# Four banks each for turns and first products, and a warm-up, in one stage of a graph network

### Which function is being tuned?

```python
msg = node_feats[src] + edge_feats
agg_mean = segment_sum(msg, dst) / maximum(deg, 1.0)[:, None]
h = (1.0 + eps[0]) * node_feats + agg_mean
h = relu(_batchnorm(h @ W1 + b1, gamma1, beta1))   # W1: 64 x 128, statistics over all 50,000 nodes
h = relu(_batchnorm(h @ W2 + b2, gamma2, beta2))   # W2: 128 x 64
```

### What does the change do?

Turns and products get four banks each, used alternately by even and odd groups, and their waits look back one group further. TensorE issues the turn of group g and then the product of group g-1. Ahead of the first group TensorE waits for two mixed groups and runs the 24 warm-up products. The class `Turn` is used in `mix_nodes` alone.

```diff
 class Turn:
-        self.ps = [s.ps(f"{name}{i}", [P, 512]) for i in range(2)]
+        self.ps = [s.ps(f"{name}{i}", [P, 512]) for i in range(4)]
...
     def turn(self, t, g, s, x):
-        if past(g, 1):
-            wait_apart(t, self.kept, 2 * g, self.passed)
+        if past(g, 2):
+            wait_apart(t, self.kept, 2 * g - 2, self.passed)
         for j in range(J):
-            last = self.nc.tensor.transpose(self.ps[j // 4][0:D, ...], x[0:Q, j * D:(j + 1) * D], self.k.ident[0:Q, 0:Q])
+            last = self.nc.tensor.transpose(self.ps[2 * (s % 2) + j // 4][0:D, ...], x[0:Q, j * D:(j + 1) * D], self.k.ident[0:Q, 0:Q])
...
     def keep(self, act, g, s):
-            self.nc.scalar.copy(self.sb[...], self.ps[h][0:D, 0:H * Q]).then_inc(self.kept, 1)
+            self.nc.scalar.copy(self.sb[...], self.ps[2 * (s % 2) + h][0:D, 0:H * Q]).then_inc(self.kept, 1)
...
 def mix_nodes(nc, k, table, mean_tab, z_t):
-        ps_z = [s.ps(f"z{i}", [P, 512]) for i in range(2)]
+        ps_z = [s.ps(f"z{i}", [P, 512]) for i in range(4)]
...
                 def product(t, g, s):
                     for h in range(2):
                         t.wait_ge(tn.kept, 2 * g + h + 1)
-                        if past(g, 1):
-                            t.wait_ge(counted, 2 * g + h - 1)
-                        nc.tensor.matmul(ps_z[h][:, 0:H * Q], k.w1[:, :], ...)
+                        if past(g, 2):
+                            t.wait_ge(counted, 2 * g + h - 3)
+                        nc.tensor.matmul(ps_z[2 * (s % 2) + h][:, 0:H * Q], k.w1[:, :], ...)
 
                 def group(g, s):
+                    back(turn, t, g, s, 0)
                     back(product, t, g, s, 1)
-                    back(turn, t, g, s, 0)
+                t.wait_ge(mixed, 2)
+                warm_up(nc, k, ps_z[3])
                 by_group(t, group, 1)
...
-                    back(lambda dve, g, s: statistics(nc, dve, g, ps_z, made, counted, stats, P), dve, g, s, 2)
+                    back(lambda dve, g, s: statistics(nc, dve, g, ps_z[2 * (s % 2):2 * (s % 2) + 2], made, counted, stats, P), dve, g, s, 2)
```

More of the change, by code:

```diff
@@ L1109, in turn @@
     def turn(self, t, g, s, x):
-        if past(g, 1):
-            wait_apart(t, self.kept, 2 * g, self.passed)
+        if past(g, 2):
+            wait_apart(t, self.kept, 2 * g - 2, self.passed)
         for j in range(J):
-            last = self.nc.tensor.transpose(self.ps[j // 4][0:D, (j % 4) * Q:(j % 4 + 1) * Q], x[0:Q, j * D:(j + 1) * D], self.k.ident[0:Q, 0:Q])
+            last = self.nc.tensor.transpose(self.ps[2 * (s % 2) + j // 4][0:D, (j % 4) * Q:(j % 4 + 1) * Q], x[0:Q, j * D:(j + 1) * D], self.k.ident[0:Q, 0:Q])
             if j % 4 == 3:
@@ L1119, in keep @@
             act.wait_ge(self.turned, 2 * g + h + 1)
-            self.nc.scalar.copy(self.sb[:, s % self.slots, h * H * Q:(h + 1) * H * Q], self.ps[h][0:D, 0:H * Q]).then_inc(self.kept, 1)
+            self.nc.scalar.copy(self.sb[:, s % self.slots, h * H * Q:(h + 1) * H * Q], self.ps[2 * (s % 2) + h][0:D, 0:H * Q]).then_inc(self.kept, 1)
 class PairTurn:
@@ L1229, in product @@
                         t.wait_ge(tn.kept, 2 * g + h + 1)
-                        if past(g, 1):
-                            t.wait_ge(counted, 2 * g + h - 1)
-                        nc.tensor.matmul(ps_z[h][:, 0:H * Q], k.w1[:, :], tn.sb[:, s % 2, h * H * Q:(h + 1) * H * Q], start=True, stop=True).then_inc(made, 1)
+                        if past(g, 2):
+                            t.wait_ge(counted, 2 * g + h - 3)
+                        nc.tensor.matmul(ps_z[2 * (s % 2) + h][:, 0:H * Q], k.w1[:, :], tn.sb[:, s % 2, h * H * Q:(h + 1) * H * Q], start=True, stop=True).then_inc(made, 1)
                 def group(g, s):
+                    back(turn, t, g, s, 0)
                     back(product, t, g, s, 1)
-                    back(turn, t, g, s, 0)
+                t.wait_ge(mixed, 2)
+                warm_up(nc, k, ps_z[3])
                 by_group(t, group, 1)
```

### Where does the old version spend its time?

How to read it: one execution, slowest core, us unless ns; L and a number is a source line. 1 busy time by engine, 2 the same in 40 slices (tenths; PEclk the granted TensorE clock), 3 DMA queues, 4 the chain that set the end, 5 groups by cost and what they waited for, 6 DMA issues and landing times. The chain is left out here.

```text
span 3793.0 us, 56822 instructions
## 1 busy us (share of the span) xinstructions
PE 3050.7 (80%) x14641; PEld 2272.2 (60%) x14641; DVE 2354.4 (62%) x4934; ACT 1173.2 (31%) x3754; POOL 1833.9 (48%) x1771
## 2 busy tenths in 40 slices
PE   6660332688888998978839999998999997999988
PEld 1120000355554443346629889887989886988987
DVE  9880996555553334678834664873564685466476
ACT  0000220122222223447714444332444332444433
POOL 1000775688800000047737777606777732777760
PEclk9775555566565558978855995995896798599598
DMA  0000444222204443569922972852693574298275
GB/s 18 19 19 20 132 141 145 28 46 46 49 32 141 140 132 98 139 187 321 322 80 66 302 256 71 268 214 85 200 305 120 180 254 177 57 302 273 66 214 161
DMA packets 318026, 552.41 MB, mean 146 GB/s; under 512 B 89149, under 2 KB 89467, under 8 KB 317675
## 3 DMA queue, kind: packets, MB, share of 16 engines
q1 hardware_dynamic: 228203, 471.37, 37.7%
q0 software_dynamic: 78400, 52.30, 7.4%
q10 hardware_dynamic: 11200, 25.91, 2.6%
HBM read 267.80 MB, written 281.55 MB: 145 GB/s over the span
## 5 line engine op out<-in xcount | busy, mean ns | idle before, releaser
L778 POOL DMA_INDIRECT layer_msg<-m_tab,kept_other x1176 | 1119.9, 952 | 653.8 <-issue 308.6
L753 PE MATMUL layer_ps_ring<-layer_msg,layer_oh 128*128 x7140 | 1116.1, 329 | 104.6 <-issue 52.0
L753 PEld LDWEIGHTS layer_ps_ring<-layer_msg,layer_oh 128*128 128x128 f32 x7140 | 1095.5, 244 | 163.5 <-issue 158.9
L731 DVE TENSOR_TENSOR layer_oh<-layer_ps_lanes,kept_match 128x1024 f32<-128x1024 f32 x450 | 550.2, 1224 | 673.1 <-PE layer_ps_ring L753 672.4
L763 ACT ACTIVATE layer_mean<-layer_ps_ring,kept_inv 128x64 f32<-128x64 f32 x2400 | 523.3, 329 | 1165.8 <-PE layer_ps_ring L753 1161.4
L337 POOL DMA_INDIRECT sorted<-early_pay,early_spot x196 | 204.9, 1045 | 663.1 <-POOLq L93 603.6
L337 POOL DMA_INDIRECT sorted<-attr_attr,early_spot x196 | 193.4, 987 | 430.5 <-POOLq L93 371.1
L778 POOL DMA_INDIRECT msg_own<-h_tab,early_other x196 | 304.3, 1552 | 105.9 <-issue 58.9
L753 PE MATMUL edges_ps_ring<-msg_own,edges_oh 128*128 x1190 | 234.2, 382 | 83.2 <-DVE edges_oh L731 34.6
L753 PEld LDWEIGHTS edges_ps_ring<-msg_own,edges_oh 128*128 128x128 f32 x1190 | 223.9, 291 | 101.8 <-issue 101.8
L763 ACT ACTIVATE edges_mean<-edges_ps_ring,kept_inv 128x64 f32<-128x64 f32 x400 | 87.2, 329 | 428.9 <-PE edges_ps_ring L753 428.9
(11 more groups left out here) (252 smaller groups left out, 4126.6 us busy)
## 6 DMA issues: line engine op xcount, KB each, us to landing
layer_y<-y_tab SPq DMA_DIRECT2D x200, 256.0 KB, 4.6
m_tab<-layer_m SPq DMA_DIRECT2D x100, 512.0 KB
layer_turned_in<-t_tab SPq DMA_DIRECT2D x150, 256.0 KB, 4.4
y_tab<-layer_y SPq DMA_DIRECT2D x150, 256.0 KB, 3.0
z_tab<-layer_mean SPq DMA_DIRECT2D x150, 256.0 KB, 3.8
layer_z<-z_tab SPq DMA_DIRECT2D x150, 256.0 KB
m_tab<-fin_m SPq DMA_DIRECT2D x50, 512.0 KB, 4.0
t_tab<-layer_rows_t SPq DMA_DIRECT2D x100, 256.0 KB, 2.9
```

Of the source, the lines that this page charges most:

```text
L731: self.nc.vector.tensor_tensor(self.oh[:, at % 3], self.lanes[:, 0:P].unsqueeze(1).to_broadcast([P, 8, P]), self.k.match[:, d, 8 * n:8 * n ...
L753: add = self.nc.tensor.matmul(self.ring[:, bass.ds(place, D)], self.oh[:, hot % 3, q, :], msg[:, bass.ds(chunk, D)], start=False, stop=Tru ...
L778: self.nc.gpsimd.indirect_dma_start(out=to(q), out_offset=None, in_=table, in_offset=bass.IndirectOffsetOnAxis(ap=index(q), axis=0), **({" ...
```

### How long did it take before?

| what | us |
|---|---|
| time, median of 3 runs | 3794.57 |
| the profiled execution's own time | 3794.96 |
| its span in the profile | 3793.0 |
| first turn of `mix_nodes` starts at | 1166.44 |
| last statistics of `mix_nodes` end at | 1438.96 |
| first warm-up product of `second_product` starts at | 1450.20 |

### Did it help?

The edit saved 3.0% of the run time.

The kernel takes 3678.86 us (median of 4, 3673.7 to 3683.92) against 3791.15 us before (median of 4): ratio 0.9704, 95% interval 0.9677 to 0.973. The forecast was 3685 us in 3668 to 3740.

A forecast was written before the change was run, and what follows sets the result against it. The prediction took the mix stage as bound by TensorE at half clock. Fifty groups, each 2.4 us shorter, save 120 us; less 8 to 9 us of warm-up, net 110 us: 3685 us, range 3668 to 3740.

The forecast's parts named there:

- the larger term: Mix stage: behind the warm-up TensorE's clock holds at full, halving its time a group to about 2.5 us.
- The hand-over at half clock: Mix stage, between product and turn: about 0.4 us a group lost; removing it alone saves 15 to 20 us.
- The friction: Mix stage: TensorE 2.5, VectorE 2.1 and transfers 2.6 us a group hinder each other, so a group takes 3.0 us.
- the forecast of 110: Net gain in us: 120 us saved over the mix stage's 50 groups, less the warm-up's delay.
- The warm-up's delay: Start of the mix stage: waiting for two mixed groups and warming up delays the first turn by 8 to 9 us.
- Nothing given back: Rest of the kernel: it gives back nothing of the net gain of 110 us.
- The way to the other side: Mix stage: clock stays at or returns to half; saving and warm-up nearly cancel, or 3803 us if the hand-over stays; no separate chance.

### Why was the prediction right, and where a step was not?

**The main cause.** The granted clock of TensorE in the mix stage went from 0.50 to 1.00. A group is 1,000 nodes: its turn (eight transposes) and its product (four entries of matmul). With the warm-up alone put into the kernel before (its wait for two mixed groups and its 24 products), the period of a group fell from 5.43 to 3.22 us and the kernel took 3691.01 us, ratio 0.9707 (0.9681 to 0.9734), against 0.9704 for the whole change. The wait alone, without the 24 products, left it at 3794.68 us and half clock, ratio 1.0004 (0.9989 to 1.0019). The prediction said that the clock is the larger term and that it would hold behind the warm-up; it did, through all 50 groups of every profiled execution with a warm-up, and even with the old order, where TensorE is busy in only 45.4 of 50 us.

The page "TensorE: Matmul & The Clock Gate" of the Trainium skill, section "What's actually happening", says that the throttled state is the default and that activity releases it. The warm-up agrees (0.50 before it, 1.00 behind it). The kernel before does not: TensorE was busy in all of 50 us and stayed at 0.50 for the whole stage of 272 us. Here the measurement decides.

**The hand-over at half clock: wrong.** The prediction read about 0.4 us of hand-over (time lost between product and turn) out of the 5.43 us and valued its removal at 15 to 20 us by itself. It is not a wait. With the new order and the four banks but without the warm-up, an execution at half clock has product to turn 3.63 us and turn to product 1.81 us, to 0.01 us what they were before. Entries of the product start 0.83 us apart at half clock and 0.42 us apart at full clock, so 0.3 us of the 3.63 us goes by between the product and the turn with no wait in the profile, and 0.2 us of it is still there at full clock (1.87 less 4 x 0.42). I call it TensorE's own changing over; what it consists of no run shows. The stage before was a TensorE without waits at half clock.

**The order was worth its sum for another reason.** Once the clock is full, ScalarE's copy of a turn no longer hides (a half took 0.57 us before and after): with the old order each product sits 0.31 us until it is done. Turning a group ahead removes that. Period 3.22 to 2.84 us, 18.8 us by the traces, 16 us in the medians of the same chip (3691.01 and 3674.95 us). It was invisible in the profile before, since at half clock the turn of the second half hid the copy of the first. There the copy ends at 1309.41, ahead of the product's start at 1309.56:

```profile
1308.84 0.57 ACT L1120 COPY mix_turn_sb<-mix_ps_turn 64x500 f32<-64x500 f32 x1 [4.03 <-PE mix_ps_turn L1113]
```

**The banks: nothing for the period.** The prediction did not part them from the order. With two banks each and the rest of the change the period is 2.85 us and the kernel took 3674.95 us, ratio 0.9659 (0.9631 to 0.9686); with four banks, on another chip, 0.9693 (0.967 to 0.9716). With four banks and the old order the 0.31 us wait stays. The page "TensorE: Matmul & The Clock Gate" of the Trainium skill, section "HAM oscillation — how this bites in real kernels", reports of one of its kernels that double-buffering PSUM gave no further gain. The traces here agree to about 1 us: from TensorE's first start in the stage to its aggregation (the step of VectorE that ends it) it took 151.3 us with two banks and 149.8 and 150.3 us with four, and 0.75 us of that is one idle, ahead of the second turn. Whether two banks would still let the clock rise without a warm-up was not run.

**The friction: wrong, and luckily so.** The prediction took 3.0 us a group for TensorE at 2.5 us with VectorE and transfers near it. Measured 2.84 us, all of it TensorE: 1.68 us of product, some 0.86 of transposes (sixteen took 1.87 us, 0.107 us apart), 0.3 of changing over. VectorE was busy for 35.7 of 50 us and the transfers at 0.86, and neither was waited for. So the 2.5 us was too low, because it had the changing over struck out, and the 0.5 us of friction between engines was not there at all. The two errors nearly cancel, which is luck: the 3.0 us came near the measured 2.84 us for a reason that did not hold. What is left is 50 x 0.16 = 8 us, most of the 12 us by which the stage gained more than the forecast of 110 (121.9).

**The warm-up's delay: right in size.** The prediction had the first turn 8 to 9 us later. It started at 1174.37 instead of 1166.44 us, 7.9 us later, 7.04 us of it the 24 products. The net cost to the stage is smaller, since the transposes behind a warm-up run at full clock (the first sixteen 1.80 us instead of 3.39). From TensorE's first start to the aggregation the stage took 149.8 us with the products and 144.3 us in an execution at full clock without them: 5.5 us.

**Nothing given back: not quite.** The span gained 6.9 us less than the stage, 1.6 us of it in the next stage. The remaining 5.3 us, in the stages behind, were not followed up.

**The way to the other side** was that the clock stays at half because this mix of work had never raised it. Behind the warm-up that did not happen in any of 21 executions. With the new order and four banks but no warm-up it happened in 5 of 16: those took 3792 to 3809 us, no faster than before, so the 15 to 20 us that the prediction counted as saved in this case was not there. Nor would 15 to 20 us saved and 8 to 9 us paid nearly cancel, as the prediction has it: some 6 to 12 us would be left.

**What the prediction did not have.** It gave the clock to the warm-up and to nothing else. In the other 11 of the 16 executions without a warm-up the clock rose all the same, and they took 3663.92 to 3687.96 us. So the new order and the banks together can bring the clock by themselves, though not each time.

### What carries over to other kernels?

Read the granted clock of a stage before its waits: a stage whose TensorE is busy all the time at 0.50 may have its largest gain in the clock. Here a short dense burst in front was worth 109 us (3800.35 to 3691.01, medians on one chip) and the reordering behind it 16 us. After that look again, since work of other engines that was hidden at half clock (here a copy of 0.57 us) comes onto the path at full clock, and that is when the order pays. Extra buffers had nothing to give to the period here, since no row showed a wait for the old ones.

### What was not expected of the hardware?

The clock of one and the same stream can come out either way and then stay. Sixteen transposes after some 11 us of rest and the product behind them ran at 0.50 for the whole stage in one profiled execution, and in two others the clock rose to 1.00, at the end of the transposes or in the first product behind them, and stayed there for the whole stage. Of 16 executions without warm-up, with the turn a group ahead and four banks, 11 rose; of 47 with the product ahead of the next turn and two banks (35 of before and 12 with the wait alone) none did, though TensorE has no longer gaps there by the trace. The first stream starts with sixteen transposes, the second with eight and then a product, and the sixteen run without a gap only with four banks. Whether order, banks or both give the clock its chance, and why the steady stream behind never raised it later, is open. With the 24 products of the warm-up it rose in 21 of 21. They cost 5.5 us of the stage by the traces. Executions that rose without them took 3663.92 to 3687.96 us, against 3670.39 to 3690.26 us for the new order with the warm-up (medians on one chip 3669.29 and 3682.9 us, ranges overlapping); one that does not rise is about 120 us slower, so a median of a few executions of such a kernel says little until one knows on which side each fell.
